# The last head's last step: scores of tiles 0 to 14 ahead of tile 14's values, and the maximum in two parts

## The diff under test

In the last step of the last head, TensorE computes tile 15's scores against tiles 0 to 14 as soon as tile 14's exponentials are done, then tile 14's values; it turns tile 15's keys and computes its own block's scores between the second and third block of those values, and ScalarE's copies follow that order. VectorE takes tile 15's maximum in two parts (banks 4 to 6, bank 7) and combines them. In every head the last gather of tile 15 increments a semaphore of its own, and the sums of its last quarter wait for three gathers, the last sum for the fourth.

```diff
-                    ).then_inc(gathered[t % RING][k // QK], 16)
+                    ).then_inc(last_in if t == T - 1 and k == TOPK - 1 else gathered[t % RING][k // QK], 16)
...
             def landed(h, t, q):
-                dve.wait_ge(gathered[t % RING][q], h * (16 * QK * (T // RING)) + 16 * QK * (t // RING + 1))
+                per = [16 * (QK - (q == QUARTERS - 1 and s == T - 1)) for s in range(t % RING, T, RING)]
+                dve.wait_ge(gathered[t % RING][q], h * sum(per) + sum(per[:t // RING + 1]))
...
+                if t == T - 1:
+                    dve.wait_ge(last_in, h * 16 + 16)
                 settle()
...
-            score_max(T - 1)
+            dve.wait_ge(s_full, 1)
+            dve.sem_inc(s_full, -1)
+            v.reduce_max(npart[:, 0:1], ps[:, 4:7, :].rearrange("p b n -> p (b n)"), X, negate=True)
+            dve.wait_ge(s_full, 1)
+            dve.sem_inc(s_full, -1)
+            v.reduce_max(npart[:, 1:2], ps[:, 7, :], X, negate=True)
+            v.drain()
+            v.tensor_tensor(nmax[:, 1:2], npart[:, 0:1], npart[:, 1:2], ALU.min).then_inc(nmax_full, 1)
...
-            def turned_out(t, parity):
+            def turned_out(t, parity, key=None):
                 for b in range(t // 4 + 1):
+                    if key and b == 2:
+                        key_out(key)
...
                     softmax(t - 1)
-                    key_out(t)
-                    turned_out(t - 1, PARITY[t - 1])
+                    turned_out(t - 1, PARITY[t - 1], t)
...
+                past_scores(t)
+                own_scores(t)
+
+            def past_scores(t):
+
                 for at in range(0, t * P, 512):
                     w = min(512, t * P - at)
-                    m.matmul(ps[:, 4 + at // 512, 0:w], qT[:, t % 8, :], kT[:, at:at + w], start=True, stop=True)
+                    ins = m.matmul(ps[:, 4 + at // 512, 0:w], qT[:, t % 8, :], kT[:, at:at + w], start=True, stop=True)
+                return ins if t else None
+
+            def own_scores(t):
...
-            def values(t, parity):
+            def values(t, parity, key=None):
...
-                    if b < last:
+                    if b < last and not (key and b == 1):
                         turn_probs(b + 1)
...
+                    if key and b == 1:
+
+                        turn_keys(key)
+                        pe.wait_ge(kt_sb, 1)
+                        pe.sem_inc(kt_sb, -1)
+                        own_scores(key)
+                        turn_probs(b + 1)
...
                 if last and t == T - 1:
-                    turn_keys(t)
-                    scores(t)
-                    values(t - 1, PARITY[t - 1])
+                    past_scores(t).then_inc(s_full, 1)
+                    values(t - 1, PARITY[t - 1], t)
                     return
```

More of the change, by code:

```diff
@@ L174, in build @@
         nmax = sb("nmax", [P, 2])
+        npart = sb("npart", [P, 2])
         psum_row = sb("psum_row", [P, 4])
@@ L202, in build @@
         gathered = [[sem(f"gathered{i}_{q}") for q in range(QUARTERS)] for i in range(RING)]
-        slot_free = sem("slot_free")
+        slot_free, last_in = sem("slot_free"), sem("last_in")
         kv_full, kt_full, kt_sb = sem("kv_full"), sem("kt_full"), sem("kt_sb")
```

## The program it belongs to

```python
def _L1_ffn_ref(x, Wq_pk, pk_keys, Wq, keys_table, values_table, Wo):
    q = (x @ Wq).reshape(b, n, HEADS, DIM) * DIM ** (-0.5)
    kv_scores, indices = _pk(x, Wq_pk, pk_keys)          # 16 rows for each row and head
    ind = indices + offsets[None, None, :, None]
    k = jnp.einsum('bnhk,bnhkd->bnhd', kv_scores, keys_table[ind])
    v = jnp.einsum('bnhk,bnhkd->bnhd', kv_scores, values_table[ind])
    sim = jnp.einsum('bihd,bjhd->bhij', q, k)
    sim = jnp.where(causal, sim, neg)
    attn = jax.nn.softmax(sim, axis=-1)
    out = jnp.einsum('bhij,bjhd->bhid', attn, v)
    return out.transpose(0, 2, 1, 3).reshape(b, n, HEADS * DIM) @ Wo
```

## The kernel as it stood

| what | value |
|---|---|
| time, median of 3 runs (lowest to highest) | 2907.96 us (2907.4 to 2912.3) |
| profiled execution: its own time | 2903.62 us |
| profiled execution: span, first to last instruction | 2901.7 us |
| mean granted TensorE clock, share of full | 0.696 |
| VectorE busy | 2380.6 us (82%) |
| GpSimd busy | 1962.1 us (68%) |
| TensorE matmul busy | 1609.8 us (55%) |
| ScalarE busy | 761.3 us (26%) |
| GpSimd indirect DMA (L282), 2048 of them | 954 ns each, 1954.5 us busy, 747.1 us idle ahead of them |

### Profiler output for the unedited kernel

One profiled execution on the slowest core, in us unless ns is written; L12 is line 12 of the kernel. 1 busy time (PEld: TensorE's weight loads), 2 busy tenths in 40 slices (PEclk: granted clock), 3 DMA queues, 4 the chain that ended last, 5 costly groups with the idle time before them and its releaser, 6 DMA issues. The chain is left out here.

```text
span 2901.7 us, 31873 instructions
## 1 busy us (share of the span) xinstructions
PE 1609.8 (55%) x7386; PEld 1238.1 (43%) x7386; DVE 2380.6 (82%) x8326; ACT 761.3 (26%) x1884; POOL 1962.1 (68%) x2064
## 2 busy tenths in 40 slices
PE   6847636564556445554555445554556455644555
PEld 6847624453344334442334334442344333533334
DVE  6678889999788888888888888887888878888873
ACT  5737511222122211221122112221122112221222
POOL 0001767777777777777777777777777777777774
PEclk9968855886667656785678657775677557765677
DMA  4200233333333333333333333333333333333332
GB/s 164 92 1 14 79 89 106 108 105 107 105 108 106 106 105 105 108 106 105 105 108 105 106 105 108 105 106 105 105 108 105 106 105 108 105 106 105 106 105 78
DMA packets 109528, 291.26 MB, mean 100 GB/s; under 512 B 34128, under 2 KB 41808, under 8 KB 107344
## 3 DMA queue, kind: packets, MB, share of 16 engines
q0 software_dynamic: 98304, 268.57, 32.6%
q1 hardware_dynamic: 10080, 20.97, 2.1%
q10 hardware_dynamic: 1008, 0.33, 0.0%
HBM read 288.69 MB, written 1.05 MB: 100 GB/s over the span
## 5 line engine op out<-in xcount | busy, mean ns | idle before, releaser
L282 POOL DMA_INDIRECT ring<-table,rows x2048 | 1954.5, 954 | 747.1 <-issue 587.3
L736 DVE SCALAR_TENSOR_TENSOR ps<-ring,wgt,ps 128x256 f32<-128x256 f32 x1792 | 865.2, 483 | 316.8 <-DMA ring<-table,rows 290.0
L1529 PE MATMUL ps<-ident,work 128*128 128x128 f32 x1088 | 261.8, 401 | 527.1 <-PEq L1522 527.1
L1529 PEld LDWEIGHTS ps<-ident,work 128*128 128x128 f32 x1088 | 201.7, 211 | 583.9 <-issue 583.9
L1543 PE MATMUL ps<-pts,work 128*128 128x128 f32 x2176 | 423.3, 361 | 35.2 <-PEq L1541 34.3
L1543 PEld LDWEIGHTS ps<-pts,work 128*128 128x128 f32 x2176 | 386.8, 269 | 83.5 <-issue 81.4
L1514 PE MATMUL ps<-work,qT 128*128 128x512 f32 (+3 forms) x576 | 311.2, 681 | 65.3 <-PEq L1511 65.3
L1249 ACT ACTIVATE pts<-ps 128x512 f32<-128x512 f32 (+2 forms) x320 | 168.7, 533 | 338.8 <-ACTq L1248 338.4
L1241 ACT ACTIVATE work<-ps,nmax 128x128 f32<-128x128 f32 (+15 forms) x128 | 149.3, 1167 | 320.0 <-ACTq L1239 320.0
L1506 PE MATMUL ps<-ident,work 128*128 128x128 f32 x128 | 47.1, 368 | 320.7 <-PEq L1504 320.7
L1514 PEld LDWEIGHTS ps<-work,qT 128*128 128x128 f32 x576 | 125.8, 240 | 196.9 <-issue 196.9
(11 more groups left out here) (234 smaller groups left out, 2690.6 us busy)
## 6 DMA issues: line engine op xcount, KB each, us to landing
ring<-table,rows POOLq DMA_INDIRECT x2048, 2.8
staged<-adj_in SPq DMA_DIRECT2D x16, 1024.0 KB, 4.8
xs<-x_in SPq DMA_DIRECT2D x4, 256.0 KB, 6.3
wpkq<-w_pkq SPq DMA_DIRECT2D x8, 128.0 KB, 2.3
out<-xs SPq DMA_DIRECT2D x1, 832.0 KB, 4.4
keyd<-pk_keys SPq DMA_DIRECT2D x16, 32.0 KB, 2.4
wo<-w_o SPq DMA_DIRECT2D x8, 64.0 KB
out<-xs SPq DMA_DIRECT2D x1, 192.0 KB, 2.1
```

The source lines that it names most:

```text
L282: nc.gpsimd.indirect_dma_start(ring[:, t % RING, k, :], None, table_d, bass.IndirectOffsetOnAxis(ap=rows[:, t % RING, k:k + 1], axis=0),). ...
L736: return v.scalar_tensor_tensor(out, row, w, acc_ps, ALU.mult, ALU.add)
L1529: ins = m.transpose(ps[:, 2 + (parity + b) % 2, j % 4 * P:(j % 4 + 1) * P], prob[:, t % 2, j * P:(j + 1) * P], ident[:, :])
```

## A guess before measuring

The prediction took the tail to be bound by tile 15's keys, then TensorE's work: last exponentials at 2870.7 + 6.2 + 3.3 = 2880.2, 7.5 us earlier, giving 2900.6 us, range 2897.5 to 2904.5.

## On the chip

About level: a run takes 0.36% less time than it did.

| kernel | time, median | lowest to highest | runs |
|---|---|---|---|
| before | 2911.23 us | 2907.4 to 2912.87 | 9 |
| after | 2900.84 us | 2897.1 to 2903.43 | 9 |

The ratio after to before is 0.9964, 95% interval 0.9954 to 0.9974. On 2911.23 us that is 10.5 us less, with 7.6 to 13.4 us in the interval. The kernel is faster.

The account below looks back on a forecast made before the run.

Parts of the forecast that it names:

- Upstream nothing moves: Through the heads: gathers stay paced by GpSimd at one row per 1.25 us; the new VectorE wait costs nothing.
- The end hangs on the keys while TensorE idles: Last 36 us: the end waits for tile 15's keys, while TensorE idled over 9 us after tile 14's exponentials.
- The early scores take 5.2 us and end inside the old wait: Last head's last step: scores of tiles 0 to 14 start near 2865.45, end at 2870.7, at half clock.
- Key turn, copy and own scores put in 3.3 us: Amid tile 14's values: these add about 3.3 us, with the third block's turn no longer overlapped.
- The semaphore keeps the keys from holding TensorE: Tile 15's last sums: three run a gather earlier, so keys are there at about 2873.5, before two value blocks end.
- The maximum in two parts is hidden: Tile 15's maximum on VectorE: the large part is done early, the small one ends near 2877.5, before the exponentials.
- All behind the exponentials is as before.: From tile 15's exponentials to the end: no change in time was expected.
- the clock as what decides: TensorE's clock in the tail: full clock for the scores gives some 8 us, half clock throughout the broken-up stretch towards 2 us.

## Review

### Why the prediction was right, and where its sum was off

The main cause of the measured 10.5 us (interval 7.6 to 13.4) is TensorE's order in the last head's last step. Tile 15's keys are ready only when the last gathered row is summed. Two pieces of work that do not need them, tile 15's scores against tiles 0 to 14 and half of tile 14's values, moved from behind the keys into the time in which TensorE had idled, waiting for them. From the end of the last sum to the start of tile 15's exponentials it took 12.98 us before and 5.92 us after. That is 7.06 of the 9.24 us by which the stretch from the last gather to the end shrank, 31.86 to 22.62 us. With the new order but without the separate semaphore of the last gather it was 22.80 us, so 9.06 of the 9.24 us come with the order, among them some that the order brings through TensorE's clock. With only the scores of tiles 0 to 14 moved this stretch was 26.70 us, with only half of tile 14's values moved 26.47 us, and both kernels timed faster than before (ratios 0.9979 and 0.998).

The forecast was 2900.6 us and the median is 2900.84. That closeness is luck. The forecast was a gain of 7.4 us from 2907.96 us, the median of three executions of the kernel before. Nine of them gave 2911.23 us (and later sets 2908.94 and 2908.03), and the gain was larger than forecast. The steps of the prediction, one by one:

- **Upstream nothing moves.** This held. It had been said that the separate wait would not slow the earlier heads. Between the same two gathers, 1894 us apart, the traces before and after differ by 0.07 us.
- **The end hangs on the keys while TensorE idles.** This held, as the two moved pieces show. Moved alone, the scores saved 3.89 us. In the old place they had taken 5.01 us, and about 1.0 us came back behind the keys at half clock, in the own scores and the eight turns of tile 14's probabilities (1.92 instead of 1.04 us). Half of the values, moved alone, saved 2.79 us; all of them had taken 6.2 us.
- **The early scores take 5.2 us and end inside the old wait.** This term was too small, and its source was misread. The 5.35 us before were taken for the price at half clock, but the granted clock was 0.50 from 2875.84 to 2879.50 and 0.98 from 2879.60 to 2881.00 there: the last of those matmuls ran at full clock. After the change the scores took 6.15 us, at a granted clock of 0.52 up to 2873.30, and still ended as VectorE began its last sums. The Trainium skill, page "TensorE: Matmul & The Clock Gate", Part 1, says that half clock is the default, that activity lifts it, and that the moment of the change varies from run to run. The traces agree: in six kernels, one execution each, the same eight score matmuls behind idle time took 5.01, 5.05, 5.35, 5.67, 6.14 and 6.15 us.
- **Key turn, copy and own scores put in 3.3 us.** This term was too large. These are what was to be added between the two halves of tile 14's values. From the start of the turns of tile 14's probabilities (2873.63) to tile 15's exponentials (2881.85) it took 8.22 us, 2.0 more than the 6.2 of the values before. The third block's turn and the fourth's ran as one stretch of 0.93 us behind the own scores. The two misses partly cancel: up to the end of the early scores it took 0.7 us more than forecast, behind them 1.3 us less. For the exponentials' start I forecast 7.5 us earlier, and measured against the last gather they came 17.84 - 9.77 = 8.07 us earlier.
- **The semaphore keeps the keys from holding TensorE.** The keys were indeed summed (2875.93) 1.02 us before TensorE turned them (2876.95). But without it they would have held TensorE only briefly: with the semaphore alone undone the stretch was 22.80 us instead of 22.62. Put alone into the kernel before, it brought the last sum 1.2 us nearer to the last gather. Its worth depends on the order. The Trainium skill, page "DMA: Bandwidth & Descriptors", section "Why a DMA increments its semaphore by 16 and not by 1", warns that with two DMAs in flight on one semaphore a count can be reached before the earlier one has landed; that is a reason for a semaphore of its own rather than a lower count. No run here shows it.
- **The maximum in two parts is hidden.** This held: the combined maximum was there at 2879.53, 2.3 us ahead of the exponentials. But a maximum in one part was hidden too, 3.61 us ahead of them in the kernel before and 0.96 us with the early values alone, so no run shows that the split gained anything.
- **"All behind the exponentials is as before."** This step failed, to the good. The stretch from the exponentials to the end took 14.02 us before and 12.85 us after, because its first turns and values ran at full clock (1.06 and 1.13 us instead of 1.93 and 1.84). I had named the clock as what decides, but looked for it in the stretch ahead of the exponentials only.

So the forecast 7.5 us lacked 1.7 us of the 9.24: 0.57 from the two terms that partly cancel, 1.17 from the clock in the last stretch. The clock by itself is not the main cause. With useless matmuls in TensorE's idle time and the old order, the late scores fell from 5.35 to 3.46 us and the stretch from the last gather to the end to 29.79 us, 2.1 us under before. The two overlap: by estimate from these figures, moving scores that already run at full clock would have been worth about 1.9 us less. The rest of the timed 10.5 us can't be told from run-to-run differences, which are larger: one and the same early gather started anywhere between 975.7 and 981.1 us in the seven profiles, and the spread (390.5 to 396.0 us) was there at the 65th gather, ahead of all code in which these kernels differ.

Left open: why the last stretch has full clock. It had it in all three kernels in which half of tile 14's values stand ahead of the keys (12.84 to 12.87 us), and not in the four others (13.88 to 14.04 us), the one with useless matmuls among them. In all of them TensorE does little before it, in before and after alike 2.49 us with one pair of matmuls in it (2887.39 to 2889.88 and 2881.55 to 2884.04), so that gap alone does not decide. Each kernel has one profile, and no run isolated it. For the same reason differences of a few tenths of a microsecond, such as the semaphore's 0.2 us, rest on two profiles alone.

### What to carry to other kernels

At the end of a kernel, list what each in-order engine still has to do when the last input lands, and move ahead of that wait whatever does not need the input, down to parts of one operation: each piece saves time as long as it fits into the wait, and what overruns the wait is not saved (0.9 us here). Stop when the engine is busy until the input comes; from there an earlier input is worth little (0.2 us here instead of 1.2). To judge a gain of a few microseconds in a kernel of milliseconds, measure from a fixed event near the change to the end, not by whole spans.

### What the runs showed that I had not expected

- An idle time as short as 1.58 us ahead of the key turn was followed by eight turns at half clock (1.92 us), and one of 2.49 us with a short pair of matmuls in it by full clock (1.06 us) after the change, by half clock (1.93 us) before it. With the useless matmuls ahead of it, 1.52 us idle was followed by late scores near full clock (3.46 us). The length of the last gap does not tell the clock behind it.
- Whole executions differ by about 5 us, and in the profiles that difference is there at the 65th gather; from the early gather used here to the last all kernels agree within 0.4 us over 1894 us.
